# A graph convolution with layer norm: transposes and products in alternating cycles

### What is the reference?

```python
Ws = 0.5 * (W + jnp.swapaxes(W, -1, -2))          # W is adj
A = jax.nn.sigmoid(U @ U.T)
K = Ws * A[None, :, :]
deg = jnp.maximum(K.sum(axis=-1), EPS)
d = jax.lax.rsqrt(deg)
K = K * d[:, :, None] * d[:, None, :]
y = w_scale * jnp.einsum('bnm,bmc->bnc', K, x)
out = _layernorm(x + y, axis=-1)
```

### Which lines change?

TensorE's order becomes eight cycles a pass: in each, some rows and mirrors are transposed and then one unit, the four turns of one (I, m), is multiplied. All forty rows of batch b are built in pass b; the first three units of a batch are multiplied in its own pass (cycles 5 to 7), the other five in the next. Rows rotate over four PSUM banks instead of two, the transposed result lies in `acc`, and `psY` is gone. `x` is loaded once per batch by GpSimd into one of two buffers and scaled in place; the residual is added to the scaled `x`, with `d` squared in its factor and in the epsilon. `d` comes in four parts instead of three. VectorE multiplies a row two rows behind its sum instead of one. `U` is spread and transposed in fp32, and `A` comes from one fp32 matmul per row instead of two bf16 ones.

```diff
-    TURNS = [(I, m, r) for I, m in ((0, 0), (1, 0), (0, 1), (1, 1), (2, 0), (3, 0), (2, 1), (3, 1)) for r in range(S)]
+    UNITS = [(0, 0), (1, 0), (0, 1), (2, 0), (1, 1), (3, 0), (2, 1), (3, 1)]
+    TURNS = [(I, m, r) for I, m in UNITS for r in range(S)]
...
+    CYCLES, EARLY_UNITS = 8, 3
+    ROW_ENDS = (6, 11, 16, 20, 24, 29, 35, 40)
+    MIRROR_ENDS = (0, 3, 10, 14, 18, 22, 26, 29)
+    Y_CYCLES = (3, 5)
...
+    TIMES_LAG = 2
+
+    SCALE_CYCLES = (4, 5, 7, 0)
+    DEVIATION_CYCLE, MEAN_CYCLE = 0, 6
+    RESIDUAL_CYCLES = (3, 5)
+
+    PARTS = ((0, 1), (1, 2), (2, 3), (3, 4))
...
+    def cycle(q, builds, late):
+
+        turns = []
         if builds:
+            rows = range(ROW_ENDS[q - 1] if q else 0, ROW_ENDS[q])
+            turns += [(n / len(rows), "row", 0, g) for n, g in enumerate(rows)]
+            mirrors = range(MIRROR_ENDS[q - 1], MIRROR_ENDS[q]) if q else range(0)
+
+            first, apart = (0.6, 1 / len(mirrors)) if 0 < q < CYCLES - 1 else (0.5, 0.2)
+            turns += [((n + first) * apart, "mirror", 0, g) for n, g in enumerate(mirrors)]
+        if late and q == 0:
+            mirrors = range(MIRROR_ENDS[-1], MIRRORS)
+            turns += [((n + 0.1) / len(mirrors), "mirror", -1, g) for n, g in enumerate(mirrors)]
+        if late and q in Y_CYCLES and (builds or q < CYCLES - EARLY_UNITS):
+            turns += [(0.5, "transpose_y", -1, Y_CYCLES.index(q))]
+        return [turn[1:] for turn in sorted(turns)]
+
+    def vector_cycle(q):
+
+        rows = list(range(ROW_ENDS[q - 1] if q else 0, ROW_ENDS[q]))
+        turns = []
+        for n in range(len(rows) + TIMES_LAG):
+            if n < len(rows):
+                turns += [("sum", rows[n])]
+            if n >= TIMES_LAG:
+                turns += [("times", rows[n - TIMES_LAG])]
+        between = []
+        for piece, at in enumerate(SCALE_CYCLES):
+            if q == at:
+                turns += [("scale", (piece, 0)), ("scale", (piece, 1))]
+            if q == (at + 1) % CYCLES:
+                between += [("scale", (piece, k)) for k in range(2, 7)]
...
+        if q in RESIDUAL_CYCLES:
+            turns += [("residual", RESIDUAL_CYCLES.index(q))]
+        for n, turn in enumerate(between):
+            turns.insert(min(2 * n + 1, len(turns)), turn)
+        return turns
...
-        psT = ctx.enter_context(nc.psum_tensor("psT", [P, 2, SQ], fp32))
+        psT = ctx.enter_context(nc.psum_tensor("psT", [P, S, SQ], fp32))
...
-                    nc.tensor.matmul(outer_bank[r][:, 0:SQ - c0], UT_still[:, rows], UT_moving[:, cols],
-                                     start=True, stop=False)
-                    nc.tensor.matmul(outer_bank[r][:, 0:SQ - c0], UT_low[:, rows], UT_low[:, cols],
-                                     start=False, stop=True).then_inc(uu_ready, 1)
...
+                    nc.tensor.matmul(outer_bank[r][:, 0:SQ - c0], UT[at, rows], UT[at, cols],
+                                     start=True, stop=True).then_inc(uu_ready, 1)
...
+            def run_pass(b, odd, first, second, builds, late):
+                for q in range(CYCLES):
+                    for kind, back, g in cycle(q, builds, late):
+                        if kind == "transpose_y":
+                            transpose_y(b + back, g)
+                        elif kind == "mirror":
+                            transpose_k(b + back, *MIRROR_ROWS[g], first)
+                        else:
+                            transpose_w(b + back, *ROWS[g], first, second)
+                            if first and g in OUTER_AT:
+                                outer(OUTER_AT[g])
+                    unit = (q + EARLY_UNITS) % CYCLES
+                    if builds and unit < EARLY_UNITS:
+                        if first and unit == 0:
+
+                            pe.wait_ge(a_ready, SUMS)
+                        for r in range(S):
+                            product(b, odd, *UNITS[unit], r, first)
+                    if late and unit >= EARLY_UNITS:
+                        for r in range(S):
+                            product(b - 1, 1 - odd, *UNITS[unit], r, False)
```

More of the change, by code:

```diff
@@ L76, in graph_conv_norm @@
+    PART_ROWS = tuple(S * STEPS.index((I, S - 1)) + S for I in range(S))
+    PART_MIRRORS = (MIRROR_AT[0, S - 1] + 1, MIRROR_AT[2, S - 1] + 1, MIRROR_AT[7, S - 1] + 1, MIRRORS)
     halves = (slice(0, NT // 2), slice(NT // 2, NT))
     OUTER_AT = {1 + OUTER_EVERY * (s - 1): s for s in range(1, NS)}
[L81 to L96, removed]
-        if builds:
[L98 to L108, removed]
@@ new lines, in vector_cycle @@
+    def vector_cycle(q):
[12 more added lines that the diff above has]
+                between += [("scale", (piece, k)) for k in range(2, 7)]
+        if q == (SCALE_CYCLES[3] + 1) % CYCLES:
+            between += [("scale_y", 0)]
+        if q == DEVIATION_CYCLE:
+            between += [("deviation", 0)]
+        if q == DEVIATION_CYCLE + 1:
+            between += [("deviation", k) for k in range(1, 5)]
+        if q == MEAN_CYCLE:
+            between += [("mean", 0)]
+        if q in RESIDUAL_CYCLES:
[3 more added lines that the diff above has]
+        return turns
@@ L235, in load @@
                 for n in range(0, NTURNS, S):
-                    if first and n + 2 * S == NTURNS:
-                        sp.wait_ge(ut_ready, 3)
+                    if first and n + S == NTURNS:
+                        sp.wait_ge(uu_ready, SUMS)
                     for r in (1, 0, 2, 3):
@@ L285, in transpose_w @@
                         pe.wait_ge(w_in[J][I // 2][c], 16 * (b + 1))
-                if not first or g >= 2:
-                    pe.wait_ge(sum_done, b * SUMS + g - 1)
+                if first and g >= 2:
+                    pe.wait_ge(sum_done, g - 1)
+                elif second and g < 2:
+                    pe.wait_ge(sum_done, b * SUMS)
+                elif not first:
+                    pe.wait_ge(sum_done, b * SUMS + g - S + 1)
                 for c in range(r if I == J else 0, S):
-                    last = nc.tensor.transpose(psT[:, g % 2, c * P:(c + 1) * P],
+                    last = nc.tensor.transpose(row_bank(g, first)[:, c * P:(c + 1) * P],
                                                square(J, I, c, r * P, (r + 1) * P), ident[:, :])
@@ L305, in transpose_k, with product @@
                 last.then_inc(kt_ready, 1)
-            def product(b, I, m, r):
+            def product(b, odd, I, m, r, first):
                 if r == 0:
                     pe.wait_ge(xs_ready, b * S + I + 1)
+                    if I == 0 and not first:
+                        pe.wait_ge(z_ready, 2 * (b - 1) + m + 1)
                 for h in range(2):
-                    last = nc.tensor.matmul(acc[h * C:(h + 1) * C, m * SQ:(m + 1) * SQ], xs[:, I * S + r, :],
+                    last = nc.tensor.matmul(acc[h * C:(h + 1) * C, m * SQ:(m + 1) * SQ], X[odd][:, I * S + r, :],
                                             K[:, I, m, r, h, :], start=(I == 0 and r == 0),
@@ L320, in transpose_y @@
                 for q in range(S):
-                    last = nc.tensor.transpose(psY[:, h * SQ + q * P:h * SQ + (q + 1) * P],
+                    last = nc.tensor.transpose(acc[:, h * SQ + q * P:h * SQ + (q + 1) * P],
                                                yT[:, q * P:(q + 1) * P], ident[:, :])
                 last.then_inc(y_ready, 1)
[L325 to L332, removed]
-                    else:
-                        transpose_w(b + back, *ROWS[g], first)
-                        if first and g in OUTER_AT:
-                            outer(OUTER_AT[g])
@@ L338, in transpose_u @@
-            def transpose_u(parts, banks):
-                for t in range(NT):
-                    t0 = t % (NT // 2) * P
-                    last = nc.tensor.transpose(banks[t * 2 // NT][:, t0:t0 + P],
-                                               parts[:, t, :, :].rearrange("p g r -> p (g r)"), ident[:, :])
+            def run_pass(b, odd, first, second, builds, late):
[18 more added lines that the diff above has]
+                            product(b - 1, 1 - odd, *UNITS[unit], r, False)
@@ L343, in transpose_u @@
+            def transpose_u(h, bank):
+                pe.wait_ge(u_spread[h], 1)
+                for t in range(NT // 2):
+                    last = nc.tensor.transpose(bank[:, t * P:(t + 1) * P],
+                                               U_spread[:, h * NT // 2 + t, :, :].rearrange("p g r -> p (g r)"),
+                                               ident[:, :])
                 last.then_inc(ut_ready, 1)
             pe.wait_ge(ident_ready, 1)
-            pe.wait_ge(still_spread, 3)
@@ L361, in _ @@
-            with pe.Fori(2, B) as b:
-                run_pass(b, False, True, True, True, True)
-            run_pass(B, False, True, False, True, True)
+            transpose_u(0, ut_banks[0])
+            transpose_u(1, ut_banks[1])
+            for h in range(2):
```

(183 more changed lines are left out.)

186 lines of the change are left out of this document (42 added, 144 removed).

### What does the profiler show before the change?

The page is one execution under the profiler, slowest core; times in us unless marked ns, Lnnn a source line. Parts: engine busy times, 40 slices in busy tenths (PEclk is TensorE's granted clock), DMA queues, the critical chain, the costliest instruction groups (busy, mean ns, idle before and its releaser), DMA issues.

```text
span 580.0 us, 11620 instructions
## 1 busy us (share of the span) xinstructions
PE 543.9 (94%) x3261; PEld 296.8 (51%) x3264; DVE 429.2 (74%) x1482; ACT 245.6 (42%) x930; POOL 45.5 (8%) x35
## 2 busy tenths in 40 slices
PE   4898999999999999999999999999999999999991
PEld 4566444664456544664356544564446643565430
DVE  3679755987768777886869778697769877697635
ACT  3887322352334434352524434353334524344342
POOL 1000000000120010200111000200102001200120
PEclk9999999999999999999999999999999999999997
DMA  8996689757988589967898689986898689984011
GB/s 251 408 409 174 226 292 287 273 173 275 314 299 275 198 291 305 324 202 253 304 288 290 210 272 316 322 267 195 298 293 296 201 282 313 302 274 124 0 38 36
DMA packets 61893, 147.21 MB, mean 254 GB/s; under 512 B 27312, under 2 KB 27312, under 8 KB 61872
## 3 DMA queue, kind: packets, MB, share of 16 engines
q1 hardware_dynamic: 45296, 135.94, 69.6%
q0 software_dynamic: 2016, 7.34, 4.4%
q10 hardware_dynamic: 14560, 3.67, 2.8%
HBM read 142.74 MB, written 4.19 MB: 253 GB/s over the span
## 4 chain that ended last, share of the span: by engine, by line
PE 83%; DVE 5%; DMA 4%; issue 3%; SPq 3%; ACT 2%; ACTq 1%; DVEq 0%
PE acc L312 41%; PE psT L290 21%; PE psM L303 18%; DMA K<-in_adj_dram 4%; SPq L244 2%; PE psY L321 1%; DVE K L390 1%; ACT psY L616 1%; DVE K L380 1%; ACT K L584 1%; DVE K L478 1%; DVE work L433 1%; DVE K L441 1%; ACTq L645 0%; DVE nwt L403 0%
## 5 line engine op out<-in xcount | busy, mean ns | idle before, releaser
L312 PE MATMUL acc<-K,work 128*64 128x512 f32 x1024 | 266.5, 613 | 9.1 <-DVE work L433 9.1
L380 DVE TENSOR_TENSOR K<-psT,K 128x512 f32<-128x512 f32 (+1 forms) x320 | 193.5, 607 | 108.3 <-PE psT L290 106.8
L584 ACT ACTIVATE K<-psM 128x512 f32<-128x512 f32 (+3 forms) x288 | 151.4, 527 | 263.5 <-PE psM L303 262.9
L390 DVE SCALAR_TENSOR_TENSOR K<-K,A 128x512 f32<-128x512 f32 (+1 forms) x320 | 197.3, 618 | 0.1
L290 PE MATMUL psT<-ident,K 128*128 128x128 f32 x1088 | 176.1, 280 | 3.1 <-DMA K<-in_adj_dram 1.5
L290 PEld LDWEIGHTS psT<-ident,K 128*128 128x128 f32 x1088 | 122.4, 141 | 109.7 <-DVE K L380 66.1
L303 PE MATMUL psM<-ident,K 128*128 128x128 f32 x960 | 154.7, 278 | 2.2 <-ACT K L584 1.5
L303 PEld LDWEIGHTS psM<-ident,K 128*128 128x128 f32 x960 | 109.2, 140 | 67.6 <-ACT K L584 38.1
L312 PEld LDWEIGHTS acc<-K,work 128*64 128x64 f32 x1024 | 54.6, 135 | 70.3 <-issue 56.7
L584 ACT ACTIVATION_READ_ACCUMULATOR K<-psM 128x1 f32 x288 | 56.7, 197 | 0.0
L680 POOL TENSOR_TENSOR work<-work,nmean 128x1024 f32<-128x1024 f32 x7 | 13.3, 1899 | 291.3 <-DVE nmean L452 291.3
(11 more groups left out here) (70 smaller groups left out, 161.6 us busy)
## 6 DMA issues: line engine op xcount, KB each, us to landing
K<-in_adj_dram SPq DMA_DIRECT2D x256, 512.0 KB, 5.9
work<-in_x_dram POOLq DMA_DIRECT2D x7, 512.0 KB, 8.4
work<-in_x_dram ACTq DMA_DIRECT2D x14, 256.0 KB, 5.7
out_dram<-work POOLq DMA_DIRECT2D x7, 512.0 KB, 8.9
work<-in_x_dram SPq DMA_DIRECT2D x2, 256.0 KB, 10.2
K<-in_x_dram SPq DMA_DIRECT2D x1, 512.0 KB, 4.0
out_dram<-K SPq DMA_DIRECT2D x2, 256.0 KB, 2.6
A<-in_L_gnn_U_dram SPq DMA_DIRECT2D x1, 128.0 KB, 3.0
```

What stands on the lines that cost most here:

```text
L312: last = nc.tensor.matmul(acc[h * C:(h + 1) * C, m * SQ:(m + 1) * SQ], xs[:, I * S + r, :], K[:, I, m, r, h, :], start=(I == 0 and r == 0) ...
L380: nc.vector.tensor_tensor(row, psT[:, g % 2, c0:SQ], row, ALU.add).then_inc(sum_done, 1)
L390: nc.vector.scalar_tensor_tensor(row, row, 1.0, A[:, A_AT[s, r]:A_AT[s, r] + SQ - c0], ALU.mult, ALU.mult, accum_out=part[:, I * S + r, J: ...
L584: nc.scalar.activation(square(J, I, c, 0, n), psM[:, g % 2, 0:n], ACT.Copy, accum_out=part[:, J * S + c, at:at + 1]).then_inc(k_low, 1)
```

### How long did it take before?

| what | value |
|---|---|
| time, median of 3 (lowest, highest) | 580.57 us (580.24, 582.94) |
| span of the profiled execution | 580.0 us |
| TensorE matmul busy | 543.9 us (94%) |
| TensorE weight load busy (overlaps) | 296.8 us (51%) |
| VectorE busy | 429.2 us (74%) |
| ScalarE busy | 245.6 us (42%) |
| chain of waits: share of TensorE | 83% (products 41%, row transposes 21%, mirror transposes 18%) |
| granted TensorE clock, mean in each stretch up to 560 us | 1.00 |
| HBM traffic | 253 GB/s over the span |
| first row sum on VectorE starts | 18.71 us |
| last product ends, first drain's transposes follow | 560.58 us |

### What was expected?

The prediction took TensorE to bound the steady passes, with switches between products and transposes as the cost to save. First pass 66, seven passes 423 and 33 us behind them sum to 522 us, range 507 to 546.

### What happened to the run time?

The kernel now needs 3.8% more time.

The kernel after takes 604.06 us (median of 4 runs, 600.27 to 607.45), the kernel before 581.62 us beside it: a ratio of 1.038, 95% interval 1.0324 to 1.0437. It is 22 us slower, where 522 us were forecast. One execution here, of 584.57 us by the last kernel of the experiments, counts as slow for its kernel and is left out of that kernel's time and ratio.

The account below looks back on a forecast made before the run.

Parts of the forecast that it names:

- That TensorE saves most of its switches between products and transposes: In a steady pass on TensorE, grouped units and 264 transposes take 58.8 us with switches, 8 us under today's pass.
- all but 1.7 us of it: In the steady passes, new waits for scaled x and last-row mirrors take some 1.7 us, giving 60.5 us a pass.
- the 60.5 forecast: Time of one steady pass in us, new waits included; seven passes make 423 us.
- That the first pass would end near 66 us: At the start, row sums begin near 12 us and forty rows cost VectorE about 52 us.
- The shorter preparation of `U`: At the start, preparing U shrinks, so row sums begin near 12 us instead of 18.71.
- That 33 us stand behind the last pass: After the last pass: 22 transposes 2.4 us, five units 17.9 us, closing normalisation of one half about 12 us.
- The way to a slower kernel that the prediction named: VectorE runs dry during a unit, TensorE waits at the next mirrors; 70 us a pass, 589 us; slower given 0.03.

Follow-up runs that it names:

- the last kernel of the experiments: The kernel after with GpSimd's reload of x held back until unit (3,0)'s loads landed and the loop over pairs of passes written out: 576.04 us, ratio 0.9903.

### Why was the prediction wrong?

522 us were forecast as 66 us for the first pass, seven passes of 60.5 us, and 33 us behind them. In the profiled execution of 605.7 us the first pass ended at 88.4 us, the seven passes took until 565.9 us (68.2 us each), and 39.8 us came behind. That is 22 us, 55 us and 7 us over the forecast.

**That TensorE saves most of its switches between products and transposes** was right. Sixteen records of products without a break took 3.58 us again. With the loads of `adj` for batches 1 to 7 cut to an eighth, TensorE was busy 59.74 us for the 392 matmul records of a pass, where the kernel before needed 65.46 us for 394, both at a granted clock of 1.00.

**That the passes would then keep all but 1.7 us of it** is the step that failed, and with it the sign. The forecast looked for waits on VectorE, for scaled `x` and for mirrors, and put waits for `adj` at nothing. The scaled `x` cost 3.7 us in the whole run and the mirrors 15.0 us; the part of both that fell into the seven passes, about 9.7 us, is 1.4 us a pass, so the waits that were forecast had about the right size. The forecast did not ask when a unit's next load is let go and when its data are wanted: in the new order a pass has eight cycles, each of transposes and then one unit of four turns, and the next batch's load into a unit's place starts as the unit is multiplied. That of unit (3,0), multiplied in cycle 2, is wanted at cycle 4, about 8 us after the unit ends, and in the passes with full traffic the slowest of its four parts took 8.3 to 10.7 us from issue to landing. TensorE waited 26.9 us for `adj` after the first load, against 1.5 us in the whole kernel before: 17.75 us there, and 9.15 us in cycle 2, where the load of unit (2,0) is wanted about 7 us after that unit ends. After most of the longer waits it ran at the lower clock for some microseconds (a mean of 0.97 between 200 and 500 us, against 1.00 before). The main cause of the measured outcome is this lateness: with the loads of batches 1 to 7 cut to an eighth, all waits for these batches' loads went, the clock was 1.00, and the kernel took 561.4 us instead of 604.1. Of these 43 us, 4.7 us are shorter waits where the loop jumps back. From its second to its eighth pass a pass then took 61.6 us (431.0 us from 89.0 to 520.0, over seven), close to the 60.5 forecast, so the sum without the transfers was sound.

What makes those loads late is mostly other traffic at the wrong moment. With GpSimd's store and reload of `x` cut to a sixteenth the kernel took 578.4 us, with 3.6 us of these waits left of 26.9; with all bytes moved, but the reload held back until unit (3,0) had landed, 584.6 us, with 15.1 us left. In cycle 2 the store begins only after the wait, and pass 1, which has neither store nor reload, waited 1.46 us there; why that load came late was not tested by itself. The kernel before moves more bytes of `x` than this one, since it loads `x` twice, and did not suffer. By its plan a row was built at least 5.5 turns after the last turn that let its load go, some 11.5 us at 66.9 / 32 us a turn; that this slack is what saved it is argued from the plan, no run changed it.

**That the loop costs nothing** was not said but taken for granted. Since the two buffers of `x` alternate, the body of the loop holds two passes, and at each of the two jumps back VectorE started nothing for about 7 us. Written out, the kernel took 595.2 us, 9 us less. Together with the held-back reload it took 576.0 us, a ratio of 0.990 (0.9868 to 0.9939) to before. The kernel before, with one pass in the body, jumps back five times, and its trace has no such wait on TensorE; that the longer body is the reason is argued, no run changed it alone.

**That the first pass would end near 66 us**, by VectorE's 52 us for forty rows, failed as well: it ended at 88.4 us. The shorter preparation of `U` brought next to nothing: row sums were to begin near 12 us instead of 18.71, but TensorE waited 5.3 us, until 17.24, for the first load of `adj`, and they began at 18.44. That is over 6 of the 22 us. Behind that, VectorE was not the limit; it was busy 28.45 us between 40 and 80 us. Until about 44 us four transposes took 0.85 us, the pace of the lower clock (in another execution of the same first pass the granted clock is 0.50 from 24 to 42 us), and then mirrors waited for VectorE in cycles that have no product between them (0.7 to 2.2 us each). With matmuls for `A` over 128 partitions the clock rose some 20 us earlier, but these matmuls took 3.44 us a step instead of 2.0, and the first pass was no shorter. How the other 16 us divide between the clock and the mirrors stays open.

**That 33 us stand behind the last pass** was 7 us short. The closing part after the last product took 12 us, as forecast. Before it the last mirrors waited 2.6 us for ScalarE, and the granted clock averaged 0.80 over the 39.8 us, so that the products took longer: twelve turns 12.3 us, against 10.5 us with the loads of `adj` cut to an eighth.

**The way to a slower kernel that the prediction named**, VectorE running dry during a unit, was not the one that happened: with the loads of `adj` cut to an eighth, in the same order of work, TensorE was busy 291 us of the 300 from 200 to 500 us.

### What carries over to other kernels?

When work is regrouped so that an engine runs without breaks, look at what each finished group lets go: the time between the end of a group and the first use of its buffer's next content must cover a whole load, with whatever else is on the transfer engines at that moment. Price a wait for data on TensorE with the slow stretch behind it: here 1.7 us after waits of 2.2 to 3.7 us. Ask whether work that no longer has to be done at the start was what the start waited for. A loop's jump back can have a price too, here some 4.5 us each.

### What did the runs show of the hardware that was not expected?

- The wait after a loop's jump back depends on the traffic: TensorE's gap was 3.1 to 3.2 us with full loads of `adj` and 0.71 to 0.85 us with the loads cut to an eighth.
- TensorE stayed at the lower clock from 17 to about 44 us although it was busy nearly all the time with narrow fp32 matmuls (16 partitions) and transposes: eight transposes took 1.97 us, and in the execution with the reload of `x` held back, whose first pass is the same, the granted clock is 0.50 from 24 to 42 us (in that of the kernel after the column reads 1.00, against the pace). With the matmuls for `A` over 128 partitions it was at the higher clock by 24.8 us, in the one execution profiled (granted 1.00, eight transposes in 1.04 us).
- Four transfers of 512 KB let go within about 2 us landed 4.5 to 9.6 us after their issue beside a 512 KB store and a 512 KB reload of `x`, and 3.9 to 7.1 us with these two cut to a sixteenth.
